# Reordering an opening's loads and the head of four attention stages in an eight-core decoder kernel

## The diff under test

In the opening the first load of `x` is halved (two tiles, then two), its statistics are taken per item, the turned tokens are made ahead of the first key products, the constants' products are in bf16, eight filler products stand before the start, and the load of the third context is issued ahead of the second item's query save. In the lone attentions the products that make all four groups' strips stand ahead of the scores; in AS the query and key strips of a group share a bank; `LEAD` is 12; the first turned pair stands ahead of the two scores that were before it; the fillers at the head are 4, then 5 behind a wait for the variance; the two norms ahead of AS are one, with the second's scale from the first's variance; and the values' products are spread over the slots.

```diff
-LEAD = 14
-MAXIMA_AT = 12
-STRIPS_AT = (0, 6, 8, 10)
+LEAD = 12
+MAXIMA_AT = 11
+STRIPS_DONE = {0: 0, 5: 1, 9: 2, 11: 3}
...
         def values_at(ph, g, k):
-            if k == 0 and g:
-                return [0, 1]
-            if k == 1 and g and pairs_of(ph) == 4:
-                return [2, 3]
-            return []
+            if not g:
+                return []
+            if pairs_of(ph) == 4:
+                return {0: [0], 1: [1], 2: [2, 3]}.get(k, [])
+            return {0: [0], 2: [1]}.get(k, [])
...
# SyncE
-            sp.dma_start(x_tok[:, 0:TB, :], x_tiles[:, 0:TB, :]).then_inc(x_loaded[0], 16)
+            sp.dma_start(x_tok[:, 0:QT, :], x_tiles[:, 0:QT, :]).then_inc(x_loaded[0], 16)
             sp.dma_start(first_weights_of["k"][:, :], t["A0_k_strips"]).then_inc(first_k_in, 16)
             load_context(0)
             sp.dma_start(first_small[:, :], t["A0_small"]).then_inc(first_small_in, 16)
             sp.dma_start(first_weights_of["q"][:, :], t["A0_q_strips"]).then_inc(first_q_in, 16)
+            sp.dma_start(x_tok[:, QT:TB, :], x_tiles[:, QT:TB, :]).then_inc(x_second, 16)
             load_first()
             load_context(1)
...
             save_k("A0", Batch(1), 1, k_saved[1])
+            wait(sp, "v_ready", cnt.at("v_ready", "A0", 0))
+            load_context(2)
             save_q(Batch(1))
             sp.wait_ge(strips_filled[1], 16 * 2)
             load_strips(Batch(1))
...
-            wait(sp, "v_ready", cnt.at("v_ready", "A0", 0))
-            load_context(2)
...
# GpSimd, ahead of AS
+            def two_powers():
+                pool.wait_ge(own_var, norm_at("AS"))
+                link(pool.tensor_tensor(two_rstd[:, :, :].rearrange("p n q -> p (n q)"), two_veps[:, :, :].rearrange("p n q -> p (n q)"),
+                                        neg_half[:, 0:2 * QT], ALU.pow))
+                pool.tensor_tensor(both_rstd[:, :], two_rstd[:, 0, :], two_rstd[:, 1, :], ALU.mult).then_inc(own_rstd_done, 1)
...
# ScalarE, opening
+                wait(act, "xt_ready", cnt.at("xt_ready", ph, b0))
+                nc.scalar.activation(xnT[:, :], ps_m[:, 0:S], ACT.Copy, scale=ATT[ph]["scale"]).then_inc(sig["xt_read"], 1)
                 act.wait_ge(first_biased, 1)
                 high_key_rows(0)
-                wait(act, "xt_ready", cnt.at("xt_ready", ph, b0))
-                nc.scalar.activation(xnT[:, :], ps_m[:, 0:S], ACT.Copy, scale=ATT[ph]["scale"]).then_inc(sig["xt_read"], 1)
...
# TensorE, opening
+                misc("XT", ph, b0)
                 pe.wait_ge(first_k_in, 16)
                 pe.wait_ge(ctx_in[0], 16)
                 first_keys(0)
-                misc("XT", ph, b0)
...
# TensorE, a lone attention
-                keep_clock(WARM[ph], ps_t[2])
+                keep_clock(4, ps_t[2])
+                pe.wait_ge(own_var, norm_at(ph))
+                keep_clock(5, ps_t[2])
                 misc("XT", ph, bt)
                 keep_clock(2, ps_t[2])
                 pe.wait_ge(scaled, 1)
                 wait(pe, "xt_read", cnt.at("xt_read", ph, bt))
...
+                for g in range(NG):
+                    if ph == "AS" and g == NG - 1:
+                        wait(pe, "x_new", cnt.at("x_new", "A2", OWN_BATCH["A2"], 1))
+                    strips(ph, bt, g)
                 if ph == "AS":
-                    for g in range(NG):
-                        if g == 2:
-                            wait(pe, "x_new", cnt.at("x_new", "A2", OWN_BATCH["A2"], 1))
-                        strips(ph, bt, g)
+                    take_misc(sig["v_read"], cnt.at("v_read", ph, bt))
+                    value_product(ph, bt, ps_m)
+                else:
+                    keep_clock(2, ps_m)
                 for n in range(LEAD):
-                    if ph == "AS" and n == 4:
-                        wait(pe, "sq_done", cnt.at("sq_done", ph, bt, NG - 1))
-                        value_product(ph, bt, ps_av)
-                    if ph != "AS" and n in STRIPS_AT:
-                        strips(ph, bt, STRIPS_AT.index(n))
                     if n == MAXIMA_AT:
+                        if opened:
+                            opening_masks(ph, bt, 0, 0)
                         maxima_T(ph, bt, 0)
                     own_scores(ph, bt, n)
-                if opened:
-                    opening_masks(ph, bt, 0, 0)
                 for g in range(NG):
                     for k in range(4):
                         p = pair_at(ph, k)
                         ahead = LEAD + 8 * g + 2 * k
-                        for n in range(ahead, min(ahead + 2, 8 * NG)):
+                        first = int((g, k) != (0, 0))
+                        leading = range(ahead, min(ahead + 2, 8 * NG))
+                        for n in leading[:first]:
                             own_scores(ph, bt, n)
                         if p is not None:
                             turned_pair(ph, bt, g, p)
+                        for n in leading[first:]:
+                            own_scores(ph, bt, n)
                         for kt in values_at(ph, g, k):
                             values(ph, bt, g - 1, kt)
...
# TensorE, at the start
-            pe.matmul(ps_s[1][:, 0:S], fixed[:, 0, :], ones_row[:, 0:S], start=True, stop=True)
-            pe.matmul(ps_s[2][:, :], fixed[:, 1, :], ones_row[:, :], start=True, stop=True).then_inc(rows_made, 1)
+            pe.matmul(ps_s[1][:, 0:S], fixed[:, 0, :], ones_b[:, 0:S], start=True, stop=True)
+            pe.matmul(ps_s[2][:, :], fixed[:, 1, :], ones_b[:, :], start=True, stop=True).then_inc(rows_made, 1)
             pe.wait_ge(setup_pool, 1)
+            keep_clock(8, ps_t[2])
...
# VectorE
+            def two_norms(before):
+                for q in range(QT):
+                    wait(dve, "o_ready", cnt.at("o_ready", before, OWN_BATCH[before], q))
+                    ins = dve.bn_stats(own_st6[:, q, :], results[q])
+                since["stats"] = link.mark(ins)
+                statistics(1, results, own_st6, own_mv)
+                link.until(since["aggregate"])
+                link(dve.tensor_scalar(two_veps[:, 0, :], own_mv[:, :, 1], EPS, None, ALU.add))
+                link(dve.reciprocal(two_veps[:, 1, :], two_veps[:, 0, :]))
+                link(dve.tensor_tensor(two_veps[:, 1, :], two_veps[:, 1, :], own_mv[:, :, 1], ALU.mult))
+                dve.tensor_scalar(two_veps[:, 1, :], two_veps[:, 1, :], EPS, None, ALU.add).then_inc(own_var, 1)
+                dve.wait_ge(own_rstd_done, norm_at("AS"))
+                for q in range(QT):
+                    ins = dve.tensor_scalar(xn[:, q, :], results[q], own_mv[:, q, 0:1], both_rstd[:, q:q + 1], ALU.subtract, ALU.mult)
+                ins.then_inc(sig["xn_done"], 1)
...
                 if ph == "AS":
-                    link(own_norm_of_result("IN", "A2", tiles(y_own)))
-                    own_norm(ph, tiles(y_own), tiles(xn)).then_inc(sig["xn_done"], 1)
+                    two_norms("A2")
                     keep_result("A2", x_own)
...
-                if ph == "AS":
-                    for g in range(NG):
-                        strip(ph, bt, "sq", g, qst[0][:, g, :], sq_banks)
-                        strip(ph, bt, "sk", g, kst[0][:, g, 0:S], sk_banks)
                 for n in range(8 * NG):
-                    if ph != "AS" and n in STRIPS_AT:
-                        g = STRIPS_AT.index(n)
-                        strip(ph, bt, "sq", g, qst[0][:, g, :], sq_banks)
+                    if n in STRIPS_DONE:
+                        strip(ph, bt, STRIPS_DONE[n])
                     maximum(ph, bt, n // 8, n % 8)
```

More of the change, by code:

```diff
@@ L58 @@
 NEXT_FFN = {"A1": "F1", "AS": "F2", "A3": "F3"}
-NORMS = ["A1", "F1", "A2", "IN", "AS", "F2", "A3", "F3", "OUT"]
+NORMS = ["A1", "F1", "A2", "AS", "F2", "A3", "F3", "OUT"]
 HEAD_S = [0, 1, 2, 3, 0, 1, 2, 3]
@@ L98, in att_counts @@
     else:
-        n |= dict(sq_ready=NG, sq_hi_done=NG, sq_done=NG)
+        n |= dict(sq_ready=NG * (ph != "AS"), sq_hi_done=NG, sq_done=NG)
     if ph == "AS":
@@ L126, in __init__ @@
     def __init__(self):
-        self.credit = {"var_done": NBLK, "rstd_done": NBLK} | {f"{x}_{n}": -1 for x in "kq" for n in ("ready", "read", "hi_done", "lo_done")}
+        self.credit = {"var_done": NBLK + 1, "rstd_done": NBLK + 1} | {f"{x}_{n}": -1 for x in "kq" for n in ("ready", "read", "hi_done", "lo_done")}
         self.per, self.base, total = {}, {}, dict(self.credit)
@@ L237, in build @@
         own_rstd = sb("own_rstd", [128, QT])
+        two_veps = sb("two_veps", [128, 2, QT])
+        two_rstd = sb("two_rstd", [128, 2, QT])
+        both_rstd = sb("both_rstd", [128, QT])
         table = sb("table", [128, 1])
@@ L252, in build @@
         ones_row = ones[0:1, :]
-        fixed = sb("fixed", [1, 2, 128])
+        fixed = sb("fixed", [1, 2, 128], BF16)
+        ones_b = sb("ones_b", [1, SK], BF16)
         lo_rows = sb("lo_rows", [128, 2])
@@ L338, in build @@
         sq_banks = [*ps_t, ps_av]
```

(90 more changed lines are left out.)

## The computation

```python
x = x + L0_xattn(_layernorm(x), ctx, ctx)             # stage A0
x = x + L0_ffn(_layernorm(x))                          # F0, quantised with a maximum over the whole batch
x = x + L1_xattn(_layernorm(x), ctx)                   # A1
x = x + L1_ffn(_layernorm(x))                          # F1, 8 experts, top 2, a shared one
x = x + L2_xattn(_layernorm(x), ctx, ctx, mask)        # A2
x = x + L2_ffn(_layernorm(x))                          # AS (causal self attention of 256 tokens), then F2 (experts)
x = x + L3_xattn(ctx, ctx, _layernorm(x), mask)        # A3
x = x + L3_ffn(_layernorm(x))                          # F3, 8 experts

def attention(q, k, v):                                # per head, DH = 8
    s = einsum('bhqd,bhkd->bhqk', q, k) * scale        # masked in A2, AS, A3
    return einsum('bhqk,bhkd->bhqd', softmax(s), v)

# head of L2_ffn: a norm of a norm, as L2_ffn is itself given _layernorm(x)
h = layernorm(x, ln1_scale, ln1_shift); x = x + attention(h, ...)
```

## Where the time went without the edit

| what | before |
|---|---|
| time, median of 3 runs | 586.8 us (585.52 to 587.48) |
| the profiled execution, its own time / span of its slowest core | 586.75 / 584.0 us |
| spans of the other cores | 577.9 to 582.6 us |
| TensorE matmuls, busy | 521.5 us, 89% |
| VectorE busy | 360.7 us, 62% |
| ScalarE busy | 327.1 us, 56% |
| chain of waits, share of the span | TensorE 72%, VectorE 12%, ScalarE 6%, DMA 2% |

### One profiled run, no edit

One profiled execution on the slowest core, in us unless ns is written; L12 is line 12 of the kernel. 1 busy time (PEld: TensorE's weight loads), 2 busy tenths in 40 slices (PEclk: granted clock), 3 DMA queues, 4 the chain that ended last, 5 costly groups with the idle time before them and its releaser, 6 DMA issues.

```text
span 584.0 us, 10803 instructions; the slowest of 8 cores (577.9 to 584.0 us)
## 1 busy us (share of the span) xinstructions
PE 521.5 (89%) x4070; PEld 318.9 (55%) x4076; DVE 360.7 (62%) x915; ACT 327.1 (56%) x628; POOL 133.6 (23%) x242
## 2 busy tenths in 40 slices
PE   6966999999999999977679999989988989799996
PEld 2423556555565655534245559934455469355596
DVE  3764799888888888545748524167246247673343
ACT  4434678888788888844803755515723333156552
POOL 5205134323324312122210203110010304103040
PEclk9997799999999999986975799977996599856999
DMA  6372072725385371003440000060020000710000
GB/s 147 96 211 86 19 195 73 240 79 166 93 275 155 127 196 49 2 1 127 126 126 2 1 1 2 1 215 2 1 72 1 2 0 2 221 70 1 1 1 9
DMA packets 40815, 46.62 MB, mean 80 GB/s; under 512 B 6518, under 2 KB 25356, under 8 KB 40764
## 3 DMA queue, kind: packets, MB, share of 16 engines
q1 hardware_dynamic: 40764, 45.94, 27.1%
HBM read 34.07 MB, written 11.86 MB: 79 GB/s over the span
## 4 chain that ended last, share of the span: by engine, by line
PE 72%; DVE 12%; ACT 6%; issue 5%; DMA 2%; SPq 2%; POOL 1%; POOLq 0%; DVEq 0%
PE ps_av L1251 16%; PE ps_s L1160 8%; PE ps_s L1183 6%; PE ps_s L1596 5%; PE ps_p L1575 4%; DVE mx L1720 4%; PE ps_p L1193 3%; PE ps_p L1235 3%; PE ps_p L1148 2%; PE ps_p L1282 2%; PE ps_p L1488 2%; PE ps_p L1277 1%; PE ps_p L1262 1%; ACT prob L888 1%; PE ps_p L1314 1%
## 5 line engine op out<-in xcount | busy, mean ns | idle before, releaser
L1720 DVE TENSOR_REDUCE mx<-ps_s 128x1 f32<-128x512 f32 x320 | 204.6, 682 | 49.4 <-PE ps_s L1160 38.4
L888 ACT ACTIVATE prob<-ps_p 128x512 f32<-128x512 f32 x256 | 139.2, 598 | 34.9 <-PE ps_p L1193 25.2
L1251 PE MATMUL ps_av<-prob,vaug 128*32 128x256 f32 (+1 forms) x1472 | 108.8, 418 | 0.6 <-ACT avs L951 0.5
L1160 PE MATMUL ps_s<-kst,qst 32*128 32x512 f32 x256 | 87.4, 497 | 4.5 <-DVE mx L1720 4.1
L896 ACT ACTIVATE prob<-ps_p 128x1024 f32<-128x1024 f32 (+1 forms) x56 | 54.8, 993 | 37.2 <-PE ps_p L1235 37.1
L1193 PE MATMUL ps_p<-qmx,kst 32*128 32x256 f32 x512 | 69.5, 334 | 2.0 <-ACT prob L888 2.0
L1160 PEld LDWEIGHTS ps_s<-kst,qst 32*128 32x128 f32 x256 | 36.2, 184 | 48.4 <-issue 22.6
L1183 PE MATMUL ps_s<-kst,qst 32*128 32x512 f32 (+2 forms) x128 | 50.8, 637 | 11.8 <-DVE mx L1723 4.3
L1251 PEld LDWEIGHTS ps_av<-prob,vaug 128*32 128x32 f32 x1472 | 40.9, 116 | 34.4 <-issue 8.6
L744 POOL CAST mpart<-mx 128x8 fp32r<-128x8 f32 x48 | 9.8, 204 | 209.0 <-DVE mx L1720 156.9
L1183 PEld LDWEIGHTS ps_s<-kst,qst 32*128 32x128 f32 x128 | 22.1, 251 | 42.6 <-DVE mx L1720 15.2
(11 more groups left out here) (324 smaller groups left out, 810.8 us busy)
## 6 DMA issues: line engine op xcount, KB each, us to landing
kst<-k_parts SPq DMA_DIRECT2D x28, 256.0 KB, 4.1
k_parts<-k_hi SPq DMA_DIRECT2D x20, 256.0 KB, 3.1
w_ffn<-in_F_w SPq DMA_DIRECT2D x18, 256.0 KB, 5.0
qst<-q_parts SPq DMA_DIRECT2D x28, 128.0 KB, 4.5
kst<-k_parts SPq DMA_DIRECT2D x3, 1024.0 KB, 6.3
k_parts<-k_lo SPq DMA_DIRECT2D x10, 256.0 KB, 3.1
ctxT<-in_ctxT SPq DMA_DIRECT2D x8, 256.0 KB, 3.3
w_ffn<-in_F_w SPq DMA_DIRECT2D x2, 1024.0 KB, 10.3
```

Source lines behind the costliest of these rows:

```text
L888: nc.scalar.activation(dst[:, S * kt:S * kt + 2 * S], ps_t[TURN[n]][:, :], ACT.Exp).then_inc(sig["exp_done"], 1)
L1160: pe.matmul(ps_s[TURN[i]][:, :], qst[bt.parity][strip, g, q * 128:(q + 1) * 128], kst[bt.parity][strip, g, :], start=True, stop=True).then ...
L1251: mm = pe.matmul(ps_av[32 * j:32 * j + 32, q0:S], vaug[p][:, kt, HG * g + j, :], prob[:, buf, j, S * kt:S * (kt + 1) - q0], start=(kt == 0 ...
L1720: dve.tensor_reduce(mx[:, buf, i:i + 1], src, AX.X, ALU.max, negate=True).then_inc(sig["max_done"], 1)
```

## Timing with the edit

New time over old: 1.0102, so slower.

The changed kernel took 592.67 us (median of 16 runs) against 587.32 us for the kernel before (16 runs): a ratio of 1.0102, with a 95% interval of 1.0071 to 1.0133. It is 1% slower, where 2.4% faster was forecast. In the profiled executions the slowest core's span went from 584.0 to 587.6 us, and the cores moved together: 585.3 to 587.6 us after, where they had spread from 577.9 to 584.0 us.

The account below looks back on a forecast made before the run. It took TensorE running dry in the opening and TensorE at half clock in the lone attentions as bounds. Terms of -6, -1, -1, -8, +1 and -1.5 gave -16.5 us; 14 off 586.8 made 572.8 us, between 565 and 581.

Parts of the forecast that it names:

- The step that failed: In A1, A2 and A3, moving strip products' hand-overs out of the scores removes idle time: -2 us in each.
- The way to the other side that was named: All four lone attentions stay at half clock from fewer fillers and a strip burst: some 5 us each, 591 us; slower 0.05.
- AS: In the self attention, taking the strip products' hand-overs out of the scores removes idle time: -2 us.
- The wait for the third context: In the opening, issuing that load earlier, well before the query save, removes TensorE's 6.07 us wait whole: -6 us.
- -1 us by a better clock behind that gap: In the opening, products behind the third context's wait, which follow a stretch with the clock at 0.53: about -1 us.
- -1 us at the start: At the kernel's start, turned tokens ahead of the first keys and the half load of x: an estimated -1 us.
- its -8 us: The opening's three terms: -6 us for the context wait, -1 us for products behind it, -1 us at the start.
- The joint norm: Ahead of AS, one tensor_scalar, statistics pair and pow dropped for three tiny operations and a multiplication: -1.5 us.
- The fillers: At the head of the attentions, five fillers behind the variance give back about 0.4 us in three stages: +1 us.
- The sum: Over the whole kernel, all terms together give -16.5 us, of which 14 were taken off 586.8: 572.8 us.

## Afterwards

### Why the prediction was wrong

The kernel got slower, 587.3 to 592.7 us, because a lead of 12 puts the score products and the turned products of a slot on the same 32-row strips of TensorE's array in A1, A2 and A3 (the attentions of layers 1 to 3), so that they no longer run side by side. A slot is a stretch of an attention's inner loop with two score products and the four products that take earlier scores again, turned; each product uses the 32 rows of its head, and the lead, `LEAD`, is how many score products stand ahead of the first turned ones. With nothing but the heads of the turned pairs exchanged, so that the two are on different strips, the changed kernel took 571.2 us; the collision costs some 21 us (20 by the ratios to the kernel before, 1.010 and 0.977), and the rest of the change gains 14 to 16. In the kernel before, the same exchange of heads makes the collision and took 604.9 us, and a lead of 12 with the heads exchanged as well took 582.4 us, so the lead matters only through the heads.

- **The step that failed** was "taking the strip products' hand-overs out of the scores removes idle time of 1 to 3 us in a stage": -2 us in each of A1, A2 and A3. It counted waits and took the products' own times as fixed. In A1 and A3 the idle time did go, 2.0 us in each (4.33 to 2.31 and 4.55 to 2.54 us on core 4), in A2 it did not (3.25 to 3.36), but TensorE's busy time rose by 4.1, 5.8 and 7.9 us, so that the three stages took 2.1, 6.0 and 5.9 us more (44.48 to 46.56, 49.29 to 55.24, 45.50 to 51.35 us). Six small products that had taken 0.74 us at half clock (a granted clock of 0.50) took 1.15 us. The Trainium skill, "TensorE: Matmul & The Clock Gate", in "Why this matters for your kernels", states that products of 32 rows run at once where each lies in a row group of its own, and gives 3.07 times for four of 512 columns; the trace agrees in kind, with 0.74 against 1.15 us for the same six. The prediction had no term for the `LEAD` line of the diff: which heads then stand side by side was not worked out.
- **How the loss is made up.** A slot of A2 took 0.42 us more at half clock (2.12 against 1.70) and 0.24 us more at full clock (1.22 against the 0.98 with the heads exchanged). Each of the three stages has ten slots with scores, so an estimate from A2's slots puts the longer slots at 7 us (all at full clock) to 13 us (all at half). The rest of the 21 us went with the clock: the mean granted clock of A1, A2 and A3 was 0.71, 0.78 and 0.63, and 0.80, 0.83 and 0.83 with the heads exchanged. As the exchange of heads gave back both, the collision caused both; the two were not measured apart.
- **The way to the other side that was named**, half clock lasting longer, with 591 us, met the time nearly (592.7) but by luck, as its cause was another. It blamed the burst of strip products (those that make the heads' rows ahead of the scores) and the fewer fillers, and expected some 5 us in each of four stages. With burst and fillers kept and the heads exchanged, the mean clock of A1 and A3 was 0.80 and 0.83, above the 0.73 and 0.74 of the kernel before, and that of A2 0.83 as before. Only AS, the self attention, ran at a lower clock than before either way, 0.67 and 0.64 against 0.72.
- **AS**, -2 us, did not come: without its norms it took 1.2 us more (38.55 to 39.79 us on core 4), with TensorE busy 37.88 us where it was 36.53 in the whole window. It lost no pairing by the lead, as one of its two turned pairs stands beside scores of its own heads with either lead; what made it slower is not shown.
- **The wait for the third context**, -6 us: the load did come earlier and the wait is gone, but a second one lay under it, ScalarE's for the fixed rows' transfer out of `prob`. TensorE's gap went from 8.92 to 4.97 us, a gain of 3.95. This was to be seen in the trace of before: the prediction said that no engine had work from 41.7 to 48.0 us, but ScalarE had 0.60 us there, which began at 45.3 us behind a transfer.
- **-1 us by a better clock behind that gap**: on the slowest core it did not come; the clock stayed at 0.50 from 40 to 62 us, where before it was back at 1.00 for 54 to 58 us. On the other seven it did get better, 0.77 to 0.81 over 42 to 62 us against 0.61 to 0.76 on the cores before; what that gave in time was not measured apart.
- **-1 us at the start** was too little: the score products began at 11.67 us and not at 14.98, so 3.3 us. The opening as a whole fell short of its -8 us: A1 began 6.7 us earlier on the slowest cores, 5.4 on core 4 and 5.2 by the median of the cores.
- **The joint norm**, -1.5 us: from the last result product to the normalised tokens it took 4.8 us before and 3.6 after, so -1.2 us. These rows of the chain of after show it, one power and no second normalisation:

```profile
431.78 1.03 POOL two_rstd L720
433.11 0.74 DVE xn L2045 x2
```

- **The fillers**, +1 us, were not measured apart.
- **The sum** of -16.5 us is near what all but the collision is worth, 14 to 16 us: without it the kernel took 571.2 us, 1.6 us from the forecast of 572.8. That is partly luck, as its terms missed both ways. With the heads exchanged A1, A2 and A3 took 2.7 us less, no less and 4.5 us less than in the kernel before, for the -2 us each (41.75, 49.32 and 41.00 us against 44.48, 49.29 and 45.50); the opening and AS gave less than their terms.

Left open: with the lead put back to 14 in the changed kernel, where nothing collides either, it took 582.1 us and not 571. The slots were as short, but A1 stayed at half clock longer (48.85 us, mean clock 0.65, against 41.75 us and 0.80 with the lead of 12 and the heads exchanged). Nor is it shown why the lead of 12 costs the kernel before more (29 us) than the exchanged heads do (18 us). The difference lies in some of the cores: with the lead of 12 five cores of the profiled run had spans of 598.3 to 600.6 us, about what the exchanged heads gave (591.5 to 602.7), and on the slowest of the other three A2 took 64.57 us where it took 53.69 on core 4. What keeps A2 at half clock on those cores is open.

### What to carry to other kernels

Where small products share the array by strips, write down for each place in the order which strips its neighbours use; a lead, an offset or a loop that is shifted by half a period changes the pairing, and no dependency or wait shows it. Look for it in the timeline: products of one kind that start with those of another, or only behind them. And where one wait ends a gap, look which other engine was also idle up to nearly the same time, since that is the gap that will be left.

### What the runs showed of the hardware

A stretch in which the profile lists TensorE as busy without a pause can still be at half clock. In A2 of the kernel after, it was listed as busy 3.00 of every 3.00 us from 387.3 to 408.3 us (the ends of its products are modelled), and the granted clock was 0.50 all the way, the lower of its two levels:

```profile
387.30:390.30 3.00, 3.00 (x10) 1.68 (x9) 2.71 (x10) 0.38 (x1) 0.41 (x2) 0.50 0.76 215
390.30:393.30 3.00, 3.00 (x15) 1.67 (x14) 2.17 (x7) 1.02 (x1) 0.00 (x0) 0.50 0.03 10
393.30:396.30 3.00, 3.00 (x15) 1.76 (x12) 2.08 (x7) 1.62 (x2) 0.41 (x2) 0.50 0.00 0
396.30:399.30 3.00, 3.00 (x11) 1.22 (x11) 1.55 (x5) 1.43 (x3) 0.00 (x0) 0.50 0.00 0
...
408.30:411.30 3.00, 3.00 (x20) 1.54 (x13) 0.32 (x1) 0.85 (x3) 0.00 (x0) 0.63 0.00 0
```

With the heads exchanged, where A2 begins 3.5 us earlier, and as busy a TensorE, the clock was back some 12 us sooner, so about 9 us sooner counted from the start of A2:

```profile
384.00:387.00 3.00, 3.00 (x12) 1.82 (x13) 2.52 (x9) 0.39 (x1) 0.34 (x2) 0.50 0.44 125
387.00:390.00 3.00, 3.00 (x16) 0.94 (x12) 2.67 (x9) 1.75 (x2) 0.00 (x0) 0.50 0.00 0
390.00:393.00 3.00, 3.00 (x16) 1.82 (x17) 1.83 (x6) 1.59 (x3) 0.41 (x2) 0.50 0.00 0
393.00:396.00 3.00, 3.00 (x22) 0.97 (x18) 2.15 (x7) 1.80 (x2) 0.00 (x0) 0.50 0.00 0
396.00:399.00 3.00, 3.00 (x22) 0.95 (x18) 1.60 (x5) 1.27 (x2) 0.00 (x0) 0.63 0.02 5
399.00:402.00 3.00, 3.00 (x35) 1.62 (x35) 1.50 (x7) 1.76 (x3) 0.41 (x2) 1.00 0.00 0
```

The kinds of products and their order are the same, but 66 of them lie in the first four windows (12 us) where the kernel after has 51. The runs don't show by what rule the clock returns, and a lost overlap is not all that holds it back: with `LEAD` at 14 in the changed kernel and no collision, A1 had a mean clock of 0.65. They do show that the lost overlap was paid for in both, the longer slots and a longer time at half clock.
